# A reservoir scan with a mixture-of-experts feed-forward on one core: VectorE's items on both sides of the cubic, and three smaller moves

## The chip, the cores and the metric

One core of a Trainium2 chip. The metric is the device time of one execution in microseconds; before the change it was 349.04 us, the median of three runs (348.44 to 350.54).

## The reference, cut to what matters

A state (q, p) of 32 sequences by 256 neurons runs through 32 steps of a fourth-order Runge-Kutta rule; the q of every step then goes through a feed-forward layer with a router, 32 experts and a shared expert, and the input x is added:

```
def _derivative(q, p, drive, coupling, bias):
    i_couple = jnp.tanh(q) @ coupling.T
    dq = q - q ** 3 / 3.0 - p + drive + i_couple + bias
    dp = EPSILON * (q + ALPHA - BETA * p)
...
    q_next = q + DT / 6.0 * (dq1 + 2 * dq2 + 2 * dq3 + dq4)
    q_next = jnp.clip(q_next, -CLAMP, CLAMP)          # CLAMP = 20; p likewise
...
logits = x @ router_w;  topw, topi = lax.top_k(softmax(logits), 4);  topw /= sum(topw)
hmid = silu(x @ w_gate[e]) * (x @ w_up[e]);  routed = sum_e combine[e] * hmid @ w_down[e]
out = x_in + silu(x @ ws_gate) * (x @ ws_up) @ ws_down + routed
```

There are 32 sequences and 32 steps, so 1024 tokens of 256 values; 32 experts have 96 hidden columns each, the shared expert 512.

## The kernel before, in words

**The scan.** The state lies transposed, 128 neurons to the partitions, two halves of neurons by 32 sequences in the free dimension (128x64 tiles). A step has four stages (k = 0 to 3), and four steps make a chunk of 16 stages; there are eight chunks. In a stage the argument y (for k = 0 the clamped q of the step before, q_new) goes to ScalarE, which makes th_hi (tanh in 16 bits), th (tanh in 32 bits) and sq (the square), and then scaled copies of y (lines 506 to 533). GpSimd makes th_lo = th - th_hi (L428). TensorE multiplies the coupling matrix, split in two 16-bit parts, with th_hi (L849 to L852) and, once th_lo is there, with th_lo (L854, L855), in two halves; this is "the coupling". VectorE makes cubic from sq and y (L639), base from cubic and the linear rest (L663), and from the coupling in PSUM and base the next y (L675) or, in the fourth stage, q_raw (L678) and, clamped, q_new (L683). So each stage is one round through ScalarE, GpSimd, TensorE and VectorE. The second state p is handled aside: in the fourth stage VectorE makes p_raw (L653) and p_now (L667), ScalarE four scaled copies of p_now (L515), GpSimd d_less_p and p_part (L418, L420), and at the first stage of the next step x_first (L433, which needs q_new) ahead of th_lo, and mixed behind it (L438).

**The feed-forward.** The four steps of a chunk give 128 tokens, and their feed-forward runs beside the scan of the next chunk, with its last part ("the lag") beside the chunk after that. The hidden columns are cut in seven groups of 512. For a group TensorE makes six gate and six up projections (L862, "unit"), ScalarE the silu (L566), VectorE the products (L757, one per expert piece), ScalarE the 16-bit high half (L573, "high"), VectorE the low half in two pieces (L767, "low"), the SP queue a transposing DMA (L386), and TensorE four down pairs (L899, L901). At a chunk's end VectorE adds the result to x in two pieces ("finish", L773, L776), and SP sends it out. The router is eleven small links on VectorE ("route"), with a tanh of ScalarE in between (L577); its logits are four 32-bit matmuls (L835).

**What sets the order.** Every engine's program is written out by hand, stage by stage, and runs in order; semaphores join them. Which feed-forward items stand in which stage is set before the program is written: MATRIX spreads TensorE's units evenly over the columns, and place() puts each VectorE and ScalarE item into the first stage with room, VectorE's room being 1180 columns, of which products, low halves and links take a planned number. In a stage VectorE issues first the pieces of weight splitting (L697; in the first three chunks only), then the feed-forward items, then cubic, the linear rest and base (before_coupling), then y (after_coupling). TensorE issues the coupling and then the stage's units. ScalarE issues tanh, the scaled copies, then splitting and silu or high, and in the fourth stage the copies of p_now last. The logits stand ahead of the coupling of a chunk's first stage, inside couple(), and lie in the same PSUM bank as the coupling (ps_scan), so the coupling of the second stage waits until the router's second link, a MAX8 (L710), has read them. In the first chunk x is transposed and scaled into the drive, one part per stage in the last seven stages (drive_of, x_transposed), and VectorE copies the next chunk's drive after the 15th stage (L691).

The three chunks in front are written out, the fourth to the eighth run as a loop, and a ninth has only the feed-forward.

Of the kernel before, what the change touches and what calls it, by code (L numbers as in the profile page):

```python
# [18 lines left out]
ALU = mybir.AluOpType  # L19
# [50 lines left out]
def build(nc, x, cond, coupling, bias, router_w, w_gate, w_up, w_down, ws_gate, ws_up, ws_down, out):  # L70
    ctx = ExitStack()
    with ctx:
# [86 lines left out]
        ps_scan = pb("ps_scan", [P, GC])  # L159
        ps_logit = ps_scan[:, SW:SW + E]  # L160
        ps_coupled = ps_scan[:, 0:SW].rearrange("p (n b) -> p n b", n=NH)
# [144 lines left out]
        for link, i in enumerate(ROUTE_AT):  # L306
            VECTOR[i].append(("route", link, 0))
            vector_load[i] += 90
        VECTOR_ROOM, SCALAR_ROOM = 1180, 1220

# [173 lines left out]
        def _(act):  # L484
# [21 lines left out]
            def tanh(c, s, k):  # L506
                act.wait_ge(y_ok, c * STG + 4 * s + k + 1)
                nc.scalar.activation(th_hi[:, :, :], arg(s, k), ACT.Tanh).then_inc(th_hi_ok, 1)  # L508
                nc.scalar.activation(th[:, :, :], arg(s, k), ACT.Tanh).then_inc(th_ok, 1)  # L509
                nc.scalar.activation(sq[:, :, :], arg(s, k), ACT.Square).then_inc(sq_ok, 1)  # L510
# [76 lines left out]
            def chunk(c, scan, ffn, pieces, before=True):  # L587
                for i in range(STG):
                    s, k = i // 4, i % 4
                    if scan:  # L590
                        tanh(c, s, k)
                        if first(c) and i == 0:
                            drive_of(0)
                            p_scaled(0)
                        y_scaled(c, s, k)
                        if k == 0 and s > 0:
                            q_high(c, s - 1)
# [5 lines left out]
                    for piece in pieces[i]:  # L603
                        split_high(piece)
                    if scan and not ffn and i > STG - NC:
                        drive_of(i - (STG - NC))
                    if ffn and before:
                        ffn_work(c - 2, SCALAR[i + STG])
                    if ffn:
                        ffn_work(c - 1, SCALAR[i])  # L610
                    if scan and k == 3:
                        p_scaled(c * SPC + s + 1)

# [11 lines left out]
        def _(dve):  # L625
# [8 lines left out]
                in1=coup_hi[:, :, :], op0=ALU.mult, op1=ALU.subtract).then_inc(coup_lo_ok, 1)  # L634

            def before_coupling(c, s, k):
                n, done = c * STG + 4 * s + k, c * SPC + s
# [8 lines left out]
                elif k == 2:  # L646
                    dve.wait_ge(y3_by_ok, 2 * done + 1)
                    dve.wait_ge(mixed2_ok, done + 1)
                    stt(out=x_last[:, :, :], in0=mixed2[:, 0, :, :], scalar=1 / 3, in1=y3_by[:, 0, :, :],
                        op0=ALU.mult, op1=ALU.add).then_inc(x_last_ok, 1)  # L650
                elif k == 3:
                    dve.wait_ge(p_most_ok, done + 1)
                    stt(out=p_raw[:, :, :], in0=arg(s, 3), scalar=NEXT_Y4, in1=p_most[:, :, :],  # L653
                        op0=ALU.mult, op1=ALU.add).then_inc(p_raw_ok, 1)
                dve.wait_ge(cubic_ok, n + 1)
# [4 lines left out]
                elif k == 3:  # L660
# [3 lines left out]
                    op0=ALU.mult, op1=ALU.add).then_inc(base_ok, 1)  # L664
                if k == 3:
                    dve.wait_ge(p_raw_ok, done + 1)
                    ts(p_now[:, :, :], p_raw[:, :, :], (CLAMP - PSHIFT) * DT / 2, (-CLAMP - PSHIFT) * DT / 2,  # L667
                       ALU.min, ALU.max).then_inc(p_now_ok, 1)

# [119 lines left out]
            def chunk(c, scan, ffn, pieces, before=True):  # L789
                for i in range(STG):  # L790
                    s, k = i // 4, i % 4

                    for piece in pieces[i]:
                        split_low(piece)
                    for n in range(max(len(VECTOR[i]), len(VECTOR[i + STG]))):

                        if ffn and before:
                            ffn_work(c - 2, VECTOR[i + STG][n:n + 1])
                        if ffn:
                            ffn_work(c - 1, VECTOR[i][n:n + 1])  # L800
                    if scan:
                        before_coupling(c, s, k)
                    if scan:
                        after_coupling(c, s, k)
# [14 lines left out]
        def _(pe):  # L819
# [12 lines left out]

            def logits(f):
                for n in range(NH):
                    last = mm(ps_logit, q_new[:, n, :, :].rearrange("p s b -> p (s b)"), router[:, n, :],  # L835
                              start=(n == 0), stop=(n == NH - 1))
                last.then_inc(logit_mm, 1)

            def couple(c, s, k, route):
                n = c * STG + 4 * s + k  # L840
                pe.wait_ge(th_hi_ok, n + 1)
                if route == "logits":
                    logits(c - 1)
                elif route == "picked":
                    pe.wait_ge(route_step, LINKS * (c - 1) + 2)
                for m in range(NH):
# [59 lines left out]
            def chunk(c, scan, ffn, before=True):  # L906
# [3 lines left out]
                for i in range(STG):  # L910
                    s, k = i // 4, i % 4
                    if scan and not ffn and i > STG - NC:
                        x_transposed(i - (STG - NC))
                    if scan:
                        couple(c, s, k, {ROUTE_PICK - 1: "logits", ROUTE_PICK: "picked"}.get(i) if ffn else None)
                    elif ffn and i == ROUTE_PICK - 1:
                        pe.wait_ge(y_ok, NC * STG + 1)
                        logits(c - 1)
                    if ffn and before:
# [60 lines left out]
```

## Time and profile before

| what | value |
|---|---|
| median of the runs | 349.04 us (348.44 to 350.54, 3 runs) |
| the profiled execution, its own time | 348.73 us |
| its span in the profile | 346.6 us |
| TensorE matmul busy | 287.8 us (83%) |
| VectorE busy | 262.1 us (76%) |
| ScalarE busy | 227.3 us (66%) |
| GpSimd busy | 141.1 us (41%) |
| mean granted TensorE clock | 0.994 |
| bytes moved by DMA | 28.41 MB |

The busy times overlap each other, since the engines run side by side. A matmul's end is modelled, so a matmul's duration is longer than the distance to the next one's start. The profiled execution lies 0.31 us under the median; its time is 2.1 us longer than its span, for what lies around the span.

### The profile page before, as it was taken

Reading aid. Unit: us, or ns where it says so; the run is one execution under the profiler, and the core shown is the slowest. Engines: PE = TensorE matmul, PEld = TensorE weight load, DVE = VectorE, ACT = ScalarE, POOL = GpSimd, SP = SyncE. Lnnn points to the kernel's source line nnn. Section 1 sums busy time; section 2 is a strip of 40 time slices with the busy share of each in tenths; the row PEclk is TensorE's granted clock in tenths of the full one; section 3 lists DMA queues with packets and bytes.
Section 4 is the critical chain, followed back from the end, with each engine's and each line's share of the span. In section 5 each row is a group of like instructions: output and inputs, shape, how many; then the busy total and the mean of one; then the engine's idle time right before and its main releaser. Section 6 shows DMA issues by size and latency. Waiting matters only on the chain.

```text
span 346.6 us, 9659 instructions
## 1 busy us (share of the span) xinstructions
PE 287.8 (83%) x2711; PEld 158.7 (46%) x2711; DVE 262.1 (76%) x1137; ACT 227.3 (66%) x1022; POOL 141.1 (41%) x364
## 2 busy tenths in 40 slices
PE   3345477678798989998999989998999899999994
PEld 2222233344355545554455545554555445554442
DVE  1687679987989859876887788786887698776450
ACT  5789776986677676766667667665775767653220
POOL 3554345553235444443445335443444444410000
PEclk9999999999989999999999999999999999999999
DMA  6997670503532222412333233323332133154353
GB/s 158 249 250 189 195 241 11 147 0 99 86 62 47 50 44 58 63 38 46 61 61 61 45 61 61 61 45 61 61 61 42 34 66 67 32 71 83 61 86 67
DMA packets 83324, 28.41 MB, mean 82 GB/s; under 512 B 76866, under 2 KB 82788, under 8 KB 83300
## 3 DMA queue, kind: packets, MB, share of 16 engines
q1 hardware_dynamic: 83300, 28.13, 39.6%
q8 instruction: 11, 0.18, 0.2%
q14 instruction: 13, 0.11, 0.1%
HBM read 12.39 MB, written 1.05 MB: 39 GB/s over the span
## 4 chain that ended last, share of the span: by engine, by line
issue 48%; POOL 20%; PE 13%; DVE 9%; ACT 4%; POOLq 2%; DMA 2%; SPq 1%; DVEq 0%; ACTq 0%
POOL th_lo L428 7%; PE ps_gate L862 4%; PE ps_up L862 3%; POOL mixed L442 3%; PE ps_out L899 3%; POOL d_less_p L418 3%; POOL p_most L446 2%; POOL q_lo L460 2%; DVE wg_lo L697 2%; PE ps_out L901 2%; DVE wu_lo L697 1%; POOL p_part L420 1%; DMA hidT<-hid 1%; POOL mixed L438 1%; DVE cubic L639 1%
## 5 line engine op out<-in xcount | busy, mean ns | idle before, releaser
L428 POOL TENSOR_TENSOR th_lo<-th,th_hi 128x64 f16<-128x64 f32 x128 | 44.3, 346 | 100.5 <-ACT th L509 100.5
L899 PE MATMUL ps_out<-wd,hidT 128*128 128x512 f16 x224 | 77.5, 380 | 0.8 <-DMA hidT<-hid 0.8
L757 DVE SCALAR_TENSOR_TENSOR hid<-ps_up,comb,silu 128x96 f32<-128x96 f32 (+2 forms) x288 | 68.8, 298 | 6.6 <-issue 3.3
L854 PE MATMUL ps_scan<-th_lo,coup_hi 128*128 128x32 f16 x256 | 43.1, 182 | 25.9 <-POOL th_lo L428 25.7
L901 PE MATMUL ps_out<-wd,hidT 128*128 128x256 f16 x224 | 61.2, 273 | 0.0
L849 PE MATMUL ps_scan<-th_hi,coup_hi 128*128 128x32 f16 x256 | 44.8, 182 | 19.2 <-ACT th_hi L508 13.5
L508 ACT ACTIVATE th_hi<-y 128x64 f16<-128x64 f32 x96 | 24.3, 253 | 53.2 <-DVE y L675 52.1
L767 DVE TENSOR_TENSOR hid<-hid 128x256 f16<-128x256 f32 x112 | 44.6, 430 | 12.5 <-ACT hid L573 12.4
L566 ACT ACTIVATE silu<-ps_gate 128x512 f32<-128x512 f32 x56 | 32.6, 582 | 24.0 <-PE ps_gate L862 24.0
L849 PEld LDWEIGHTS ps_scan<-th_hi,coup_hi 128*128 128x128 f16 x256 | 25.7, 100 | 44.2 <-ACT th_hi L508 26.3
L850 PE MATMUL ps_scan<-th_hi,coup_hi 128*128 128x32 f16 x256 | 43.9, 178 | 0.0
L852 PE MATMUL ps_scan<-th_hi,coup_lo 128*128 128x32 f16 x256 | 43.9, 178 | 0.0
L851 PE MATMUL ps_scan<-th_hi,coup_lo 128*128 128x32 f16 x256 | 43.8, 178 | 0.0
L862 PE MATMUL ps_gate<-wg_hi,tok_hi 128*128 128x512 f16 x112 | 42.8, 382 | 1.0 <-ACT tok_lo L549 1.0
L862 PE MATMUL ps_up<-wu_hi,tok_lo 128*128 128x512 f16 x112 | 42.9, 383 | 0.0
L862 PE MATMUL ps_gate<-wg_lo,tok_hi 128*128 128x512 f16 x112 | 42.9, 383 | 0.0
L862 PE MATMUL ps_up<-wu_hi,tok_hi 128*128 128x512 f16 x112 | 42.8, 382 | 0.0
L862 PE MATMUL ps_gate<-wg_hi,tok_lo 128*128 128x512 f16 x112 | 42.8, 382 | 0.0
L862 PE MATMUL ps_up<-wu_lo,tok_hi 128*128 128x512 f16 x112 | 42.7, 381 | 0.0
L855 PE MATMUL ps_scan<-th_lo,coup_hi 128*128 128x32 f16 x256 | 42.2, 178 | 0.0
L854 PEld LDWEIGHTS ps_scan<-th_lo,coup_hi 128*128 128x128 f16 x256 | 24.7, 97 | 32.1 <-POOL th_lo L428 31.5
L573 ACT ACTIVATE hid<-hid 128x512 f16<-128x512 f32 x56 | 34.3, 615 | 4.8 <-DVE hid L757 4.8
(104 smaller groups left out, 725.7 us busy)
## 6 DMA issues: line engine op xcount, KB each, us to landing
stage_g<-in_L_ffn_w_gate_dram SPq DMA_DIRECT2D x8, 384.0 KB, 5.9
stage_u<-in_L_ffn_w_up_dram SPq DMA_DIRECT2D x8, 384.0 KB, 6.4
stage_d<-in_L_ffn_w_down_dram SPq DMA_DIRECT2D x4, 768.0 KB, 6.8
out_dram<-x_tok SPq DMA_DIRECT2D x32, 32.0 KB, 1.6
x_tok<-in_x_dram SPq DMA_DIRECT2D x4, 224.0 KB, 6.1
hidT<-hid SPq DMA_TRANSPOSE x56, 3.1
stage_g<-in_L_ffn_ws_gate_dram SPq DMA_DIRECT2D x2, 256.0 KB, 3.1
stage_u<-in_L_ffn_ws_up_dram SPq DMA_DIRECT2D x2, 256.0 KB, 3.0
```

What stands on the lines that cost most here:

```text
L428: tt(th_lo[:, :, :], th[:, :, :], th_hi[:, :, :], sub).then_inc(th_lo_ok, 1)
L757: last = stt(out=hid[:, g % HS, a:b], in0=up_bank(g)[:, a:b], scalar=CSCALE if e is None else comb[:, e:e + 1], in1=silu_slot(g)[:, a:b], ...
L767: tt(hid16[:, g, 1, half], hid[:, g % HS, half], hid16[:, g, 0, half], ALU.subtract).then_inc(hlo_ok, 1)
L849: mm(acc, coup_hi[:, 0, to], th_hi[:, 0, :], start=True, stop=False)
L850: mm(acc, coup_hi[:, 1, to], th_hi[:, 1, :], start=False, stop=False)
L851: mm(acc, coup_lo[:, 0, to], th_hi[:, 0, :], start=False, stop=False)
L852: mm(acc, coup_lo[:, 1, to], th_hi[:, 1, :], start=False, stop=False)
L854: mm(acc, coup_hi[:, 0, to], th_lo[:, 0, :], start=False, stop=False)
L855: last = mm(acc, coup_hi[:, 1, to], th_lo[:, 1, :], start=False, stop=True)
L862: return mm(ps[:, :], tok[:, n, :], w[:, n, g * GC:(g + 1) * GC], start=(i == 0), stop=(i == 3 * NH - 1))
L899: mm(ps_out[:, :], hidT[:, g, i, :], wd[:, tile, :, :].rearrange("p a h -> p (a h)"), start=(g == 0 and i == 0), stop=False, skip_group_ch ...
L901: last = mm(ps_out[:, H:2 * H], hidT[:, g, GT + i, :], wd[:, tile, 0, :], start=False, stop=final, skip_group_check=True)
```

## The change

Five places are edited. (1) VectorE's feed-forward items of a stage are cut in two: items up to 600 planned columns stay ahead of cubic, the others stand between base and y; of several splitting pieces in a stage the first stays ahead and the others follow base. The planner's room for VectorE is 1280 columns instead of 1180. (2) p_raw and p_now are the first operations of VectorE in the fourth stage, and ScalarE's four copies of p_now come right after the square of that stage. (3) In the first stage of a step th_hi and th are taken of q_raw, unclamped, and the square of q_new. (4) The logits have their own PSUM bank, stand behind the coupling of the chunk's first stage, and the coupling of the second stage no longer waits for the router's links. (5) In the first chunk each part of the drive is transposed and scaled one stage earlier.

```
-        ps_logit = ps_scan[:, SW:SW + E]
+        ps_logit = pb("ps_logit", [P, GC])[:, 0:E]
...
-        VECTOR_ROOM, SCALAR_ROOM = 1180, 1220
+        VECTOR_ROOM, SCALAR_ROOM = 1280, 1220
+        EARLY = 600
+        def vector_columns(item):
+            kind, g, j = item
+            return {"route": 100, "product": 200, "low": 320, "finish": 320}[kind]
...   # ScalarE
             def tanh(c, s, k):
-                act.wait_ge(y_ok, c * STG + 4 * s + k + 1)
-                nc.scalar.activation(th_hi[:, :, :], arg(s, k), ACT.Tanh).then_inc(th_hi_ok, 1)
-                nc.scalar.activation(th[:, :, :], arg(s, k), ACT.Tanh).then_inc(th_ok, 1)
+                n, of = c * STG + 4 * s + k, arg(s, k)
+                if k == 0 and not (first(c) and s == 0):
+                    act.wait_ge(raw_ok, c * SPC + s)
+                    of = q_raw[:, :, :]
+                else:
+                    act.wait_ge(y_ok, n + 1)
+                nc.scalar.activation(th_hi[:, :, :], of, ACT.Tanh).then_inc(th_hi_ok, 1)
+                nc.scalar.activation(th[:, :, :], of, ACT.Tanh).then_inc(th_ok, 1)
+                if k == 0:
+                    act.wait_ge(y_ok, n + 1)
                 nc.scalar.activation(sq[:, :, :], arg(s, k), ACT.Square).then_inc(sq_ok, 1)
...   # ScalarE, a stage
                         y_scaled(c, s, k)
+                        if k == 3:
+                            p_scaled(c * SPC + s + 1)
...
-                    if scan and not ffn and i > STG - NC:
-                        drive_of(i - (STG - NC))
+                    if scan and not ffn and STG - NC <= i < STG - 1:
+                        drive_of(i + 1 - (STG - NC))
...
-                    if scan and k == 3:
-                        p_scaled(c * SPC + s + 1)
...   # VectorE; the same two operations leave before_coupling
+            def p_next(c, s):
+                done = c * SPC + s
+                dve.wait_ge(p_most_ok, done + 1)
+                dve.wait_ge(y_ok, 4 * done + 4)
+                stt(out=p_raw[:, :, :], in0=arg(s, 3), scalar=NEXT_Y4, in1=p_most[:, :, :],
+                    op0=ALU.mult, op1=ALU.add).then_inc(p_raw_ok, 1)
+                dve.wait_ge(p_raw_ok, done + 1)
+                ts(p_now[:, :, :], p_raw[:, :, :], (CLAMP - PSHIFT) * DT / 2, (-CLAMP - PSHIFT) * DT / 2,
+                   ALU.min, ALU.max).then_inc(p_now_ok, 1)
...   # VectorE, a stage
-                    for piece in pieces[i]:
+                    if scan and k == 3:
+                        p_next(c, s)
+                    early = pieces[i][:1]
+                    for piece in early:
                         split_low(piece)
+                    columns = 600 * len(early)
+                    late = []
                     for n in range(max(len(VECTOR[i]), len(VECTOR[i + STG]))):
-                        if ffn and before:
-                            ffn_work(c - 2, VECTOR[i + STG][n:n + 1])
-                        if ffn:
-                            ffn_work(c - 1, VECTOR[i][n:n + 1])
+                        for f, held, here in ((c - 2, VECTOR[i + STG], ffn and before), (c - 1, VECTOR[i], ffn)):
+                            if not here or n >= len(held):
+                                continue
+                            columns += vector_columns(held[n])
+                            if columns > EARLY and scan:
+                                late.append((f, held[n]))
+                            else:
+                                ffn_work(f, held[n:n + 1])
                     if scan:
                         before_coupling(c, s, k)
+                    for piece in pieces[i][1:]:
+                        split_low(piece)
+                    for f, item in late:
+                        ffn_work(f, [item])
                     if scan:
                         after_coupling(c, s, k)
...   # TensorE
             def logits(f):
+                if not first(f):
+                    pe.wait_ge(route_step, LINKS * (f - 1) + 2)
...
-                if route == "logits":
-                    logits(c - 1)
-                elif route == "picked":
-                    pe.wait_ge(route_step, LINKS * (c - 1) + 2)
...
-                    if scan and not ffn and i > STG - NC:
-                        x_transposed(i - (STG - NC))
+                    if scan and not ffn and STG - NC <= i < STG - 1:
+                        x_transposed(i + 1 - (STG - NC))
                     if scan:
-                        couple(c, s, k, {ROUTE_PICK - 1: "logits", ROUTE_PICK: "picked"}.get(i) if ffn else None)
-                    elif ffn and i == ROUTE_PICK - 1:
+                        couple(c, s, k)
+                    elif ffn and i == 0:
                         pe.wait_ge(y_ok, NC * STG + 1)
+                    if ffn and i == 0:
                         logits(c - 1)
```

## Rows read from the trace of the kernel before

**Rows 1.** Busy us of each engine by window: chunks 1 to 3, and one loop chunk.

```profile
core 0: us, PE busy (x) PEld busy (x) DVE busy (x) ACT busy (x) POOL busy (x), PEclk, DMA share, GB/s
5.06:41.56 36.50, 15.21 (x209) 9.38 (x208) 24.88 (x82) 29.50 (x133) 17.99 (x43) 1.00 1.05 235
41.56:81.00 39.44, 28.52 (x283) 14.71 (x284) 35.19 (x136) 30.25 (x129) 19.83 (x44) 1.00 0.30 88
81.00:121.67 40.67, 35.48 (x337) 19.36 (x335) 34.40 (x146) 28.74 (x127) 17.93 (x44) 0.96 0.38 74
...
231.59:268.15 36.56, 34.00 (x338) 19.00 (x336) 29.35 (x140) 24.99 (x121) 16.57 (x44) 1.00 0.28 54
```

**Rows 2.** Waits in that loop chunk: waiter <- releaser, us, times, longest.

```profile
DVE y L675 <- PE ps_scan L855: 2.0, 6, 0.4
...
DVE hid L767 <- ACT hid L573: 1.2, 1, 1.2
...
PE ps_scan L849 <- DVE top L710: 0.9, 1, 0.9
```

**Rows 3.** Timeline, third stage of that chunk: start, us, engine, line, operation.

```profile
237.39 0.38 PE L862 MATMUL ps_gate<-wg_hi,tok_lo 128*128 128x512 f16 x1
...
237.94 0.23 DVE L675 SCALAR_TENSOR_TENSOR y<-ps_scan,base 128x64 f32<-128x64 f32 x1
...
239.12 0.18 PE L849 MATMUL ps_scan<-th_hi,coup_hi 128*128 128x32 f16 x1
...
239.42 0.38 PE L899 MATMUL ps_out<-wd,hidT 128*128 128x512 f16 x1
...
239.74 0.38 PE L899 MATMUL ps_out<-wd,hidT 128*128 128x512 f16 x1
...
240.79 0.22 DVE L675 SCALAR_TENSOR_TENSOR y<-ps_scan,base 128x64 f32<-128x64 f32 x1
```

**Rows 4.** Timeline of the tenth stage, the shortest round of that chunk.

```profile
253.77 0.22 DVE L675 SCALAR_TENSOR_TENSOR y<-ps_scan,base 128x64 f32<-128x64 f32 x1
...
253.91 0.75 DVE L767 TENSOR_TENSOR hid<-hid 128x256 f16<-128x256 f32 x2
...
254.03 0.26 ACT L508 ACTIVATE th_hi<-y 128x64 f16<-128x64 f32 x1 [0.86 <-DVE y L675]
...
254.51 0.32 POOL L428 TENSOR_TENSOR th_lo<-th,th_hi 128x64 f16<-128x64 f32 x1 [0.94 <-ACT th L509]
...
254.61 0.30 DVE L639 SCALAR_TENSOR_TENSOR cubic<-sq,y 128x64 f32<-128x64 f32 x1
...
254.88 0.19 PE L854 MATMUL ps_scan<-th_lo,coup_hi 128*128 128x32 f16 x1 [0.17 <-POOL th_lo L428]
...
254.97 0.21 DVE L663 SCALAR_TENSOR_TENSOR base<-cubic,mixed 128x64 f32<-128x64 f32 x1
...
255.35 0.23 DVE L675 SCALAR_TENSOR_TENSOR y<-ps_scan,base 128x64 f32<-128x64 f32 x1 [0.17 <-PE ps_scan L855]
```

**Rows 5.** Timeline, the turn from the fourth stage to the fifth.

```profile
242.36 0.22 DVE L678 SCALAR_TENSOR_TENSOR q_raw<-ps_scan,base 128x64 f32<-128x64 f32 x1
...
242.62 0.26 DVE L683 TENSOR_SCALAR q_new<-q_raw 128x64 f32<-128x64 f32 x1
...
242.99 1.38 DVE L757 SCALAR_TENSOR_TENSOR hid<-ps_up,comb,silu 128x96 f32<-128x96 f32 x6
243.07 0.24 ACT L508 ACTIVATE th_hi<-q_new 128x64 f16<-128x64 f32 x1
...
244.06 0.31 POOL L428 TENSOR_TENSOR th_lo<-th,th_hi 128x64 f16<-128x64 f32 x1
...
244.62 0.54 DVE L663 SCALAR_TENSOR_TENSOR base<-cubic,x_first 128x64 f32<-128x64 f32 x1
```

**Rows 6.** Timeline, the end of the first chunk, and the tail's last wait.

```profile
39.96 0.29 DVE L691 COPY drive_now<-drive 128x256 f32<-128x256 f32 x1 [2.01 <-ACT drive L503]
...
338.36 0.39 PE L899 MATMUL ps_out<-wd,hidT 128*128 128x512 f16 x1 [0.82 <-DMA hidT<-hid]
```

More of the change, by code:

```diff
@@ L650, in before_coupling @@
                         op0=ALU.mult, op1=ALU.add).then_inc(x_last_ok, 1)
[L651 to L654, printed above, removed]
                 dve.wait_ge(cubic_ok, n + 1)
@@ L664, in before_coupling @@
                     op0=ALU.mult, op1=ALU.add).then_inc(base_ok, 1)
[L665 to L668, printed above, removed]
             def after_coupling(c, s, k):
@@ L837, in logits, with couple @@
                 last.then_inc(logit_mm, 1)
-            def couple(c, s, k, route):
+            def couple(c, s, k):
                 n = c * STG + 4 * s + k
                 pe.wait_ge(th_hi_ok, n + 1)
-                if route == "logits":
-                    logits(c - 1)
-                elif route == "picked":
-                    pe.wait_ge(route_step, LINKS * (c - 1) + 2)
                 for m in range(NH):
```

## The prediction

> **What bounds the kernel now.** First the busy time by chunk [rows 1]: a chunk in the loop takes 36.56 us, with TensorE busy 34.00, VectorE 29.35 and ScalarE 24.99. No engine is full, so what matters is the order inside a stage. Then who waits for whom in that chunk [rows 2]: VectorE stands 2.0 us for the coupling and 1.2 us for ScalarE's high half, and TensorE 0.9 us for VectorE's MAX8, because the logits share the coupling's bank. TensorE's real need is read from starts, since modelled durations overlap [rows 3]: eight projections lie between 237.39 and the coupling at 239.12, 0.216 each; the coupling takes 0.30 (to 239.42), a down pair 0.32 (to 239.74). The code gives a chunk 84 projections, 28 pairs, 16 couplings and four logit matmuls (about 0.5, an estimate: four small matmuls in two weight passes, longer than a coupling): 18.1 + 9.0 + 4.8 + 0.5, about **32.5 us**, a floor 4 us under today's chunk. The granted clock is 1.00 there [rows 1] and I let it stay.
>
> Last, the chain of a stage in which nothing else is late [rows 4]: y at 253.77, th_hi 254.03, th_lo 254.51, the first th_lo matmul 254.88, the next y 255.35: 1.58 us. Four such stages are 6.3, TensorE's work is 8.1 per step, so TensorE need not stand at all if each y comes early enough. Behind the first th_lo matmul lie about 0.2 of its own coupling, a mean 1.72 of projections and pairs, and 0.1 of the next coupling: 2.02. The next th_lo matmul may start 1.11 after y (254.88 less 253.77), and y comes at the earliest 0.47 after its own (255.35 less 254.88): y has 2.02 - 1.11 - 0.47 = **0.44 us of slack** in a stage. That is what the change can use.
>
> **The change, part by part.** The turn of a step: q_raw at 242.36 to th_hi at 243.07 is 0.71 [rows 5], because ScalarE waits for p_now, makes four copies of it, and only then takes tanh of the clamped q. With p_now first in the fourth stage, the copies lie beside VectorE's items, and tanh waits for q_raw alone: 0.26, as after any y [rows 4]. GpSimd still wants the clamped q for x_first, ahead of th_lo. q_new starts 0.26 after q_raw [rows 5]; for x_first behind it and th_lo behind that I estimate 0.28 each, about an operation of GpSimd in rows 4: th_lo 0.82 after q_raw where it was 1.70 (244.06 less 242.36), so the chain gains 0.9 at such a turn. The price: p_raw and p_now now depend on each other at the head of the stage, 0.26 + 0.26 + 0.13 from y, where they stood between other small operations at about 0.135 each: 0.38 more of VectorE in each of 32 fourth stages. The slack above covers it; without slack it is on the path.
>
> Logits in their own bank: the 0.9 us goes [rows 2]; the four logit matmuls move from ahead of the coupling to behind it, and are in TensorE's sum already. VectorE's first route item then waits for them up to 0.1.
>
> The planner with 1280 columns, worked out from the code: high 4 moves from the lag's first stage to the chunk's last, ahead of silu 6, and low 4 to the lag's first, so that the 1.2 us wait at the second stage goes [rows 2]. All counts of items are unchanged.
>
> Early and late items: 600 columns stay ahead of the cubic, the rest run between base and y. Six products take 1.38 [rows 5], some 0.22 each with overlap; all stood ahead of cubic and base, now three do, and three run while TensorE couples. VectorE's work per stage is equal, but y stands behind the late list. This costs nothing if the coupling is later still; otherwise all of the list's 0.2 to 1.0 us.
>
> Stage by stage with these durations, VectorE stays within the slack in 12 of 16; four stages add to the floor. The first: silu 6 must wait for gate 6 and holds up the tanh behind it, 0.2. The third keeps the router's chain through ScalarE, 2.85 from y to y [rows 3], and 2.85 - 2.02 - 0.44 = 0.4 is not absorbed; the fourth, with route items and p_next, just keeps step. In the fifth and ninth, six products meet GpSimd's mixed: base took 0.54 there [rows 5] against 0.21 elsewhere [rows 4], so y comes about 2.45 after q_raw; the stage before is 0.3 late already, and 2.45 + 0.3 - 2.02 - 0.44 = 0.25 is left, twice. The chunk: 32.5 + 0.2 + 0.4 + 0.5 = **33.6**, bounds 32.5 and 36.6 (the floor and today). Five chunks: 5 x 2.96 = 14.8 less.
>
> On that collision the Trainium skill, "SBUF — State Buffer", section "Who interferes with whom", says that a VectorE operation with two SBUF inputs and a GpSimd operation that reads SBUF exclude each other for their whole length. By this rule the late low halves, which read two SBUF tiles, would stand behind GpSimd's operations much oftener than a base does today; that is rival A. The 0.54 beside 0.21 agrees with it.
>
> Chunks 1 to 3 also carry the weight splitting [rows 1]. In the third VectorE is busy 34.40 of 40.67: at most its 6 of waits can go, and p_next takes 1.5 back; between 0 and 4.5 the later chunks are the nearest rows, I take 2.0 less. In the second (35.19 of 39.44) 0.8 less. In the first ScalarE is busy 29.50 of 36.50 and splits behind every tanh, so a turn's gain is taken back by the next split and by p_next, but for the last drive, now transposed one stage earlier: VectorE waited 2.01 for it [rows 6]; a split and the drive still lie ahead of it on ScalarE, so some 0.8 stays: 1.2 less. Bounds for the three together: 0 and 7.
>
> Tail: TensorE stands 0.82 for the transposed tile of group 4 [rows 6]; with high 4 ahead of silu 6 that tile starts earlier, and group 5's is late next: 0.5 less, bounds 0 and 1. Nothing is moved past a DMA on SP's queue, and the transposes keep their order; POOL's order is the same. Tanh of the unclamped q adds no instruction.
>
> Sum, against the profiled execution (348.73: the span of 346.6 and 2.1 around it, 0.3 under the median): 348.73 - 14.8 - 2.0 - 0.8 - 1.2 - 0.5 = 329.4, **329 us**.
>
> **The rivals.** A, VectorE becomes the bound: late lists and collisions with GpSimd use up the slack, and the chunk ends at 35.0. For it, the stretched base [rows 5]; against it, nothing is stretched in rows 4. 5 x 1.56 + 1.0 + 0.8 + 0.5 = 10.1 less: 338.5. B, the floor is reached, and the first three chunks and the tail gain nearly their bounds: 5 x 4.06 + 6.5 + 1 = 27.8 less: 321. C, slower: the wait for the square falls empty. Cubic starts 0.84 after y [rows 4], which two low halves (0.70 and 0.14 ahead of them) fill exactly today; with one early and one late, 0.35 - 0.13 = 0.22 is new VectorE time in four stages of a chunk, and p_next's 0.38 in four more: 2.4 per chunk, with only the 1.2 for the high half given back, 8 x 1.2 = 9.6 slower: 358. It decides from the point where VectorE, not TensorE, ends last in those stages; today y waits for TensorE in six stages of the chunk [rows 2], which speaks against it. D, no effect: TensorE has bubbles at each coupling, 16 of 0.2, that the order of VectorE doesn't touch; the true floor is then 36 and the time 347. Against it, in rows 3 the coupling and the pairs follow without a gap.
>
> **Chances.** Forecast (325 to 333) 0.52, A 0.26, B 0.12, D 0.06, C 0.04. The range, 320 to 340, takes in the forecast, most of A and of B. About 1%, 3.5 us, is the least that can be told from no change: faster 0.91, same 0.05, slower 0.04.
>
> **What would show it.** In the changed profile: chunks in the loop 33 to 34 us long; th_hi 0.26 after q_raw; no wait of TensorE for MAX8 and none of VectorE for the high half in the second stage; TensorE's starts back to back but for the four stages named. Wrong, if TensorE stands for th_lo in most stages (A), if VectorE stands for the square with items left behind it (C), or if the first three chunks move by more than 7.

## The result, and the profile after

343.51 us (343.02 to 344.15) against 349.02, the median of four executions of the kernel before: 0.9844 of the time before, interval 0.9819 to 0.987. It is faster, by 5.5 us where 20 were forecast, and the time lies outside the range of 320 to 340. The span fell from 346.6 to 341.6 us.

The page first: busy us of each engine with its share of the span, and the chain of work that ended last; the third line is the chain of the kernel before.

```profile
PE 289.7 (85%) x2711; PEld 159.5 (47%) x2711; DVE 275.5 (81%) x1137; ACT 229.1 (67%) x1022; POOL 152.4 (45%) x364
...
DVE 38%; issue 19%; PE 17%; ACT 15%; POOL 5%; DMA 1%; DVEq 1%; SPq 1%; POOLq 0%; ACTq 0%
...
issue 48%; POOL 20%; PE 13%; DVE 9%; ACT 4%; POOLq 2%; DMA 2%; SPq 1%; DVEq 0%; ACTq 0%
```

VectorE runs the same 1137 instructions and is busy 13 us longer than before, GpSimd 11 us with the same 364. Nothing was added for either; so operations of theirs take longer, or overlap each other less. And the chain now runs through VectorE more than through any other engine. Next the same windows as [rows 1], the first three chunks, a loop chunk and the last feed-forward (us of the window, busy us of each engine):

```profile
5.00:41.17 36.17, 15.23 (x209) 9.38 (x208) 25.92 (x81) 30.33 (x137) 21.48 (x45) 1.00 1.06 237
41.17:81.96 40.79, 30.26 (x285) 15.01 (x286) 36.66 (x138) 31.34 (x131) 20.39 (x44) 1.00 0.29 86
81.96:121.62 39.66, 35.18 (x338) 19.62 (x337) 36.39 (x147) 28.98 (x128) 19.90 (x45) 1.00 0.47 75
...
193.21:228.99 35.78, 34.12 (x338) 19.07 (x337) 31.24 (x139) 25.18 (x121) 17.68 (x44) 1.00 0.29 55
...
301.01:341.60 40.59, 36.32 (x195) 18.68 (x193) 20.57 (x85) 10.59 (x20) 0.48 (x1) 0.97 0.39 74
```

The loop chunk is 35.78 us instead of 36.56, where 33.6 was forecast; VectorE's busy time in it is 31.24 instead of 29.35. The third chunk ends at 121.62, where it ended at 121.67: the forecast had 4.0 less. The waits of that loop chunk answer [rows 2] (us in total, times, longest):

```profile
POOL x_first L438 <- DVE q_new L697: 2.0, 2, 1.1
...
DVE cubic L661 <- ACT sq L522: 1.6, 6, 0.4
PE ps_scan L878 <- POOL th_lo L433: 1.4, 4, 0.6
```

The three waits of [rows 2], VectorE's for the coupling and for the high half and TensorE's for MAX8, are all gone, as they should be; VectorE no longer waits for TensorE's coupling because in that chunk it is always the later of the two. What fills its time is seen in the timeline of a step's turn, which answers [rows 5]:

```profile
202.46 0.22 DVE L692 SCALAR_TENSOR_TENSOR q_raw<-ps_scan,base 128x64 f32<-128x64 f32 x1
...
202.71 0.26 ACT L518 ACTIVATE th_hi<-q_raw 128x64 f16<-128x64 f32 x1
...
203.08 0.77 DVE L771 SCALAR_TENSOR_TENSOR hid<-ps_up,comb,silu 128x96 f32<-128x96 f32 x3 [0.16 <-issue]
...
203.28 0.31 POOL L433 TENSOR_TENSOR th_lo<-th,th_hi 128x64 f16<-128x64 f32 x1
...
203.76 0.22 DVE L661 SCALAR_TENSOR_TENSOR cubic<-sq,q_new 128x64 f32<-128x64 f32 x1
...
203.92 0.73 POOL L443 TENSOR_TENSOR mixed<-q_by,p_part 128x256 f32<-128x256 f32 x1 [0.34 <-ACT q_by L525]
...
204.11 0.62 DVE L681 SCALAR_TENSOR_TENSOR base<-cubic,x_first 128x64 f32<-128x64 f32 x1
...
204.65 0.69 DVE L771 SCALAR_TENSOR_TENSOR hid<-ps_up,comb,silu 128x96 f32<-128x96 f32 x3
205.27 0.21 DVE L689 SCALAR_TENSOR_TENSOR y<-ps_scan,base 128x64 f32<-128x64 f32 x1
```

The chain's side of the forecast is there: th_hi 0.25 after q_raw, th_lo 0.82 after it. But base, issued at 204.11 while GpSimd's mixed runs, ends at 204.73, just behind mixed (203.92 + 0.73 = 204.65); three late products follow, and y comes 2.81 after q_raw, though th_lo was ready to be coupled more than a microsecond earlier. All bases of the loop chunk (nanoseconds: shortest, median, longest of each kind), then those of the first and fourth stages before the change:

```profile
L681 DVE SCALAR_TENSOR_TENSOR base<-cubic,x_first x4: 225/645/781, 194.8 to 221.5; 128x64 f32<-128x64 f32 x4
L681 DVE SCALAR_TENSOR_TENSOR base<-cubic,mixed x4: 210/211/211, 197.2 to 223.0; 128x64 f32<-128x64 f32 x4
...
L681 DVE SCALAR_TENSOR_TENSOR base<-cubic,x_last x4: 225/362/533, 202.2 to 228.1; 128x64 f32<-128x64 f32 x4
...
L663 DVE SCALAR_TENSOR_TENSOR base<-cubic,x_first x4: 224/310/541, 233.8 to 261.1; 128x64 f32<-128x64 f32 x4
...
L663 DVE SCALAR_TENSOR_TENSOR base<-cubic,x_last x4: 219/220/220, 242.1 to 267.9; 128x64 f32<-128x64 f32 x4
```

In three of the four first stages base meets mixed, and in two of the four fourth stages it meets p_part; in the second and third stages it meets neither and takes its 0.21. Beside the base at 204.11 these are the four stretched ones, in the first, ninth, twelfth and sixteenth stages of the chunk:

```profile
194.66 0.73 POOL L443 TENSOR_TENSOR mixed<-q_by,p_part 128x256 f32<-128x256 f32 x1
194.80 0.67 DVE L681 SCALAR_TENSOR_TENSOR base<-cubic,x_first 128x64 f32<-128x64 f32 x1
...
212.54 0.73 POOL L443 TENSOR_TENSOR mixed<-q_by,p_part 128x256 f32<-128x256 f32 x1 [0.34 <-ACT q_by L525]
212.56 0.78 DVE L681 SCALAR_TENSOR_TENSOR base<-cubic,x_first 128x64 f32<-128x64 f32 x1
...
219.09 0.62 POOL L425 TENSOR_TENSOR p_part<-drive_now,p_by 128x192 f32<-128x192 f32 x1 [0.20 <-ACT p_part L525]
219.29 0.50 DVE L681 SCALAR_TENSOR_TENSOR base<-cubic,x_last 128x64 f32<-128x64 f32 x1
...
227.94 0.59 POOL L425 TENSOR_TENSOR p_part<-drive_now,p_by 128x192 f32<-128x192 f32 x1 [0.27 <-ACT p_part L525]
228.08 0.53 DVE L681 SCALAR_TENSOR_TENSOR base<-cubic,x_last 128x64 f32<-128x64 f32 x1
```

All five end 0.07 to 0.08 us behind the GpSimd operation that began before them, and together they are 2.0 us longer than a base that meets nothing.

### The profile page after: what moved, and what is told of

Same layout as the page of the kernel before. It is cut to its first block, busy times and chain, and to the rows that moved or that the text cites. A ratio compares the mean times of both kernels' runs of the same rounds, so it can differ in the third digit from the quotient of the medians.

```text
span 341.6 us, 9690 instructions
## 1 busy us (share of the span) xinstructions
PE 289.7 (85%) x2711; PEld 159.5 (47%) x2711; DVE 275.5 (81%) x1137; ACT 229.1 (67%) x1022; POOL 152.4 (45%) x364
## 4 chain that ended last, share of the span: by engine, by line
DVE 38%; issue 19%; PE 17%; ACT 15%; POOL 5%; DMA 1%; DVEq 1%; SPq 1%; POOLq 0%; ACTq 0%
DVE hid L771 12%; PE ps_gate L886 6%; DVE cubic L661 4%; DVE base L681 4%; PE ps_up L886 4%; DVE hid L781 3%; PE ps_out L923 3%; DVE y L689 3%; POOL th_lo L433 3%; ACT th_hi L518 2%; ACT sq L522 2%; DVE p_raw L652 2%; DVE q_raw L692 2%; ACT th L519 2%; ACT y_by L525 2%
## 5 line engine op out<-in xcount | busy, mean ns | idle before, releaser
L433 POOL TENSOR_TENSOR th_lo<-th,th_hi 128x64 f16<-128x64 f32 x128 | 46.1, 360 | 97.9 <-ACT th L519 97.9
L771 DVE SCALAR_TENSOR_TENSOR hid<-ps_up,comb,silu 128x96 f32<-128x96 f32 (+2 forms) x288 | 71.1, 296 | 8.4 <-issue 3.4
L873 PE MATMUL ps_scan<-th_hi,coup_hi 128*128 128x32 f16 x256 | 45.4, 182 | 17.1 <-ACT th_hi L518 16.6
L781 DVE TENSOR_TENSOR hid<-hid 128x256 f16<-128x256 f32 x112 | 50.9, 467 | 2.8 <-ACT hid L585 1.5
L873 PEld LDWEIGHTS ps_scan<-th_hi,coup_hi 128*128 128x128 f16 x256 | 25.0, 98 | 45.2 <-ACT th_hi L518 33.6
L874 PE MATMUL ps_scan<-th_hi,coup_hi 128*128 128x32 f16 x256 | 44.4, 178 | 0.0
L876 PE MATMUL ps_scan<-th_hi,coup_lo 128*128 128x32 f16 x256 | 44.3, 178 | 0.0
L875 PE MATMUL ps_scan<-th_hi,coup_lo 128*128 128x32 f16 x256 | 44.3, 178 | 0.0
L578 ACT ACTIVATE silu<-ps_gate 128x512 f32<-128x512 f32 x56 | 32.5, 580 | 14.9 <-PE ps_gate L886 13.9
```

The costliest lines, as they stand in the source:

```text
L433: tt(th_lo[:, :, :], th[:, :, :], th_hi[:, :, :], sub).then_inc(th_lo_ok, 1)
L771: last = stt(out=hid[:, g % HS, a:b], in0=up_bank(g)[:, a:b], scalar=CSCALE if e is None else comb[:, e:e + 1], in1=silu_slot(g)[:, a:b], ...
L781: tt(hid16[:, g, 1, half], hid[:, g % HS, half], hid16[:, g, 0, half], ALU.subtract).then_inc(hlo_ok, 1)
L873: mm(acc, coup_hi[:, 0, to], th_hi[:, 0, :], start=True, stop=False)
L874: mm(acc, coup_hi[:, 1, to], th_hi[:, 1, :], start=False, stop=False)
L875: mm(acc, coup_lo[:, 0, to], th_hi[:, 0, :], start=False, stop=False)
```

## The experiments

The theory that this suggests: VectorE became the bound because the change moved base forward onto GpSimd's two long operations (**collision**). The rivals: the late lists themselves hold y (**late lists**), and p_raw and p_now, one behind the other at the head of the stage, cost more than the turn gains (**serial head**). Where loop chunks are compared, they are the sixth or the seventh chunk, at a granted clock of 1.00 in every run. In the second chunk the clock was not the same: 0.92 on average in e2, e4, p1, p3b and c1 against 1.00 in the changed kernel. In c1 the rows show 0.51, the lower of the two levels (1.2 GHz) nearly throughout, from 56 to 58 us, after 2 us in which TensorE was busy 0.83; what makes it fall is not shown, since the changed kernel also has 2 us with 0.83 (from 50 to 52 us) and keeps 1.00. Executions of c1 and p1 with a mean clock of 0.99 or more took 342.1 to 342.6 us, the others 344.2 to 345.4: some 2 to 3 us of the longer ones belong to the clock, and not to the edit.

### e1: GpSimd's long operations held until base is done

```
                     pool.wait_ge(p_part_ok, done + 1)
+                    pool.wait_ge(base_ok, n + 1)
                     tt(mixed[...])
...
                 pool.wait_ge(p_by_ok, 4 * (done + 1))
+                if not (first(c) and s == 0):
+                    pool.wait_ge(base_ok, c * STG + 4 * s)
                 tt(p_part[...])
```

> The changed kernel, with GpSimd's mixed (first stage) and p_part (fourth stage) each held until VectorE's base of that stage is done, so that base meets neither. Theory (collision): base takes 0.5 to 0.8 us in 6 of 8 first and fourth stages of a loop chunk instead of 0.22, some 2.4 us of VectorE per chunk; without it base is back at 0.2 to 0.3, VectorE's busy time falls from 31.2 to about 29.5 and the loop chunk from 35.8 to about 34, the run to 333 to 337. Rival 1 (late lists: y stands behind the items moved behind base, whatever base takes) and rival 2 (p_next's serial head): base gets shorter but the chunk stays at 35.3 or more, 341 to 344.

Measured 338.89 us, 0.968 of before (0.9635 to 0.9724): every base at 0.21 to 0.23, VectorE's busy time 29.97, loop chunk 35.06. The rivals' limit of 341 is passed, but the chunk is a microsecond longer than the theory said: the second stage of the chunk took 2.66 where the change has 1.86. There q_lo stands on GpSimd behind the held mixed, and ScalarE's tok_lo and the next tanh behind q_lo. d1 below takes that up.

### e2: all items ahead of the cubic; e3: p where it was

```
-        EARLY = 600                          # e2
+        EARLY = 10 ** 9                      # and all splits ahead of the cubic
...
-                    if scan and k == 3:      # e3: p_raw behind the cubic, p_now behind base,
-                        p_next(c, s)         #     ScalarE's copies last in the stage
```

> The changed kernel with all of VectorE's feed-forward items and splits ahead of the cubic again, everything else as changed. Rival 1 (late lists cost): faster than the change, by up to 0.3 us in each of 13 stages, 336 to 341. Theory (collision): base then comes later than GpSimd's mixed, and the stretched bases of the first stages go, but the wait of the coupling comes back: 340 to 347. If the split is what gained the 1.6%, 347 to 350.

> The changed kernel with p_raw behind the cubic and p_now behind base again, and ScalarE's four copies of p_now last in the fourth stage, as before the change. Rival 2 (p_next's serial head costs 0.38 us in each of 32 fourth stages): faster, 333 to 340. Theory (collision): p_part no longer meets base of the fourth stage (about 0.6 us per chunk back) but the turn of a step waits for the copies again, 0.2 to 0.7 each: 342 to 350.

e2: 341.43 us (0.9758, 0.9713 to 0.9803), loop chunk 34.85, no base above 0.23. e3: 338.35 us (0.9672, 0.9627 to 0.9717), loop chunk 35.35, and the third chunk ends at 118.19. So undoing either of two parts of the change makes it faster. That looks like a proof of both rivals; c1 shows that it is not. In e2 it is now the cubic of three first stages that meets mixed (0.36 to 0.52 us).

### c1: both undone

> The changed kernel with both undone: all items ahead of the cubic, and p_raw, p_now and the copies of p_now where they were. What stays is the planner, the logits' bank, tanh of the unclamped q and the earlier drive. If the costs of the late lists (343.5 to 341.4) and of p's place (343.5 to 338.4) add up: 335 to 337. If both cost through the same collisions of base with GpSimd, only one can be had: 338 to 341.

343.28 us (0.9836, 0.979 to 0.9882), as slow as the change itself: neither range was right. In the loop, where the clock is the same, the four kernels stand like this:

| loop chunk, us | p last | p first |
|---|---|---|
| all items early | 35.76 (c1) | 34.85 (e2) |
| items cut in two | 35.35 (e3) | 35.78 (the change) |

p first gains 0.9 where items are all early, the cut gains 0.4 where p is last, and together they lose both. Neither part is bad in itself. With p first, p_part and mixed come early; with the cut, base comes early; of these four kernels only the change, with both, has bases of 0.5 us and more. With all items early it is the cubic, ahead of base, that falls on mixed, most of all in c1, and it had done so in the kernel before. The first pair of lines is the kernel before, the second c1:

```profile
252.57 0.72 POOL L438 TENSOR_TENSOR mixed<-q_by,p_part 128x256 f32<-128x256 f32 x1
252.70 0.68 DVE L639 SCALAR_TENSOR_TENSOR cubic<-sq,q_new 128x64 f32<-128x64 f32 x1
...
205.48 0.73 POOL L443 TENSOR_TENSOR mixed<-q_by,p_part 128x256 f32<-128x256 f32 x1
205.58 0.71 DVE L661 SCALAR_TENSOR_TENSOR cubic<-sq,q_new 128x64 f32<-128x64 f32 x1
```

### h1: the two GpSimd operations made short, no wait or order changed

```
-                tt(p_part[:, 0:3, :, :], d[:, None, :, :].to_broadcast([P, 3, NH, B]), p_by[:, :, :, :], sub)\
+                tt(p_part[:, 0:3, :, 0:2], d[:, None, :, 0:2].to_broadcast([P, 3, NH, 2]), p_by[:, :, :, 0:2], sub)\
...
-                    tt(mixed[:, :, :, :], q_by[:, :, :, :], p_part[:, :, :, :], add).then_inc(mixed_ok, 1)
+                    tt(mixed[:, :, :, 0:2], q_by[:, :, :, 0:2], p_part[:, :, :, 0:2], add).then_inc(mixed_ok, 1)
```

This kernel leaves out the two sums for 30 of the 32 sequences and sets them to zero once at its start, so it is of use as a measurement only.

> The changed kernel with GpSimd's mixed and p_part working on 2 of 32 sequences only (the other columns stay at zero), no wait or order changed, so that these two operations last 0.1 to 0.3 us instead of 0.6 to 0.7. Theory (collision by length): base is back at 0.2 to 0.35, VectorE's busy time falls by 1 us or more per loop chunk, loop chunk 34.0 to 34.8, run 333 to 337. Rival (base is late for the order of the change, not for GpSimd's length): loop chunk 35.4 or more, 341 to 344.

330.98 us (0.948, 0.944 to 0.9521), further than the theory went: 12.5 us less than the change, with nothing moved on VectorE. One loop chunk, its engines, the two short operations and its bases:

```profile
186.30:220.28 33.98, 33.34 (x338) 19.28 (x336) 29.38 (x139) 25.15 (x122) 14.32 (x44) 1.00 0.30 58
```

```profile
L425 POOL TENSOR_TENSOR p_part<-drive_now,p_by 128x12 f32<-128x12 f32 x4 | 1.1, 268 | 0.9 <-ACT p_part L528 0.9
L443 POOL TENSOR_TENSOR mixed<-q_by,p_part 128x16 f32<-128x16 f32 x4 | 0.9, 228 | 1.1 <-ACT q_by L528 1.1
```

```profile
L684 DVE SCALAR_TENSOR_TENSOR base<-cubic,x_first x4: 224/226/281, 187.9 to 213.1; 128x64 f32<-128x64 f32 x4
...
L684 DVE SCALAR_TENSOR_TENSOR base<-cubic,x_last x4: 224/225/226, 195.0 to 219.7; 128x64 f32<-128x64 f32 x4
```

VectorE is busy 29.38 instead of 31.24, base takes 0.23 instead of up to 0.78, and the chunk is 33.98 instead of 35.78: the same 1.8 us. Over the whole run VectorE is busy 263.6, against 275.5 in the change and 262.1 before. The third chunk ends at 118.15, so 3.5 us of what the front of the kernel had failed to give came back as well. There it is not mainly base: no first stage of the change has a stretched base in these three chunks, and three fourth stages have. VectorE is busy 2.95 us less there than in the change, of which the fourth stages' bases are about 1.0, the splits 1.4 and the low halves 0.5.

### p1, p2, p3b, p4 and e4: the parts one at a time

p1 is the kernel before with 1280 columns of room; p2 with the logits' bank; p3b with p first, tanh of q_raw, the earlier drive (which p first needs) and a wait of the logits for the clamped q; p4 with the cut into early and late. e4 is the changed kernel with 1180 columns. The wait in p3b is needed: th_hi of the unclamped q comes before q_new is written, and nothing else holds logits ahead of the coupling behind q_new (p3, without the wait, has no time).

> The kernel before with nothing changed but the planner's room for VectorE, 1280 columns instead of 1180. Theory (the planner's move of high 4 and low 4 carries the gain; the other parts of the change only pay for their own collisions): the 1.2 us wait of VectorE for the high half goes from each loop chunk, 338 to 343. Rival (the parts need each other: with p's copies and the logits where they were, TensorE and the turn end last): 346 to 350.

> The kernel before with the logits in their own bank and behind the coupling, and nothing else. Theory: TensorE's 0.9 us per loop chunk goes, but y of that stage then stands for VectorE, which waits 1.2 us for high 4 first, so little is seen: 345 to 349. Rival (each removed wait counts): 0.9 x 8 less, 341 to 343.

> The kernel before with the turn of the step as changed (p_raw and p_now first in the fourth stage, ScalarE's copies right after the square, tanh of the unclamped q) and the drive one stage earlier, which that order needs, and a wait of the logits for the clamped q; all items ahead of the cubic, the old planner, the old logits' bank. In loop chunks, with all items early and the new plan, p first gained 0.9 us (35.76 to 34.85), but the first three chunks lost. Theory: the same here, loop chunks 35.7, the first chunk longer by 1: 343 to 347. Rival (p's serial head costs more than the turn gains without the new plan): 349 to 353.

> The kernel before with only the cut of VectorE's items into early and late ones (600 columns), the old plan and all else old. With p last and the new plan the cut gained 0.4 us of a loop chunk and 3.4 in the first three. Theory: with p last it meets few of GpSimd's long operations, so it gains here too: loop chunk 36.1, run 342 to 346. Rival (late lists always delay y): 349 to 353.

> The changed kernel with the planner's room for VectorE at 1180 columns again, so that high 4 stands in the lag's first stage and low 4 in its second. The wait of VectorE for that high half (1.2 us per chunk before the change) comes back if its half was what had gained: 346 to 351. If VectorE is bound by its collisions elsewhere, a part of it is hidden: 343 to 347.

| kernel | us | of before, with interval | loop chunk |
|---|---|---|---|
| p1, planner alone | 343.90 | 0.9845 (0.979 to 0.99) | 35.44 |
| p2, logits alone | 348.58 | 1.002 (0.999 to 1.0049) | 36.55 |
| p3b, turn alone | 349.76 | 1.0015 (0.9994 to 1.0036) | 36.47 |
| p4, cut alone | 344.89 | 0.9881 (0.9824 to 0.9938) | 35.94 |
| e4, all but the planner | 349.34 | 0.9986 (0.9962 to 1.0009) | 36.71 |

p1 came out a little above its theory, p2 and p4 within it, e4 within the first of its two; p3b within its rival, its theory (343 to 347) fell. One number of room in the planner is worth as much as the whole change: without it the other four parts together give nothing measurable, though the cut alone gives some 4 us (p4), and with it they add nothing. The logits' 0.9 us wait of TensorE [rows 2] was worth nothing alone, because y of that stage stood for the high half at the same time.

### d1, f1 and g1: the change without its collisions

d1 is e1 with q_lo issued ahead of the held mixed. f1 also takes p_raw and p_now from the head of the stage and puts each behind an early item, and the router's fifth link, which waits for ScalarE's tanh, behind base. g1 is f1 with p at its old place in the three chunks with weight splitting.

```
+                    if s > 0:                                    # d1: GpSimd, ahead of mixed
+                        q_low(c, s - 1)
...
-                            if columns > EARLY and scan:         # f1: VectorE
+                            if (columns > EARLY or held[n][:2] == ("route", 5)) and scan:
                                 late.append((f, held[n]))
                             else:
                                 ffn_work(f, held[n:n + 1])
+                                if todo:                          # p_raw, then p_now
+                                    todo.pop(0)(c, s)
```

> The run with mixed and p_part held behind base (338.9), and q_lo issued ahead of mixed on GpSimd. In that run the chunk's second stage was 2.65 us where the change has 1.86, since q_lo stood behind the held mixed, and tok_lo and tanh of ScalarE behind it. Theory: that stage is back at 1.9, loop chunk 34.4, run 334 to 336. Rival (q_lo only trades places with base in its collision): 338 to 340.

> The same, and two more edits on VectorE: p_raw and p_now each behind an early item instead of one behind the other at the head of the fourth stage, so that neither waits for the result before it, and the router's fifth link (which waits 0.8 us for ScalarE's tanh) behind base. Theory: 0.25 us of each fourth stage and 0.5 us of each chunk's third stage go, loop chunk about 33.2, run 326 to 331. Rival (TensorE's own floor of 32.5 plus bubbles already bounds the run before it): no more than 1 us below it.

> The fastest run so far (330.6), with p_raw, p_now and the copies of p_now at their old places in the three chunks that carry the weight splitting, and at the new ones in the loop. There p last ended the third chunk at 118.2 us, p first at 120.5 to 121.6. Theory (the earlier p_part and mixed of GpSimd meet the 0.95 us splits of VectorE there): third chunk's end at 118, loop chunks 33.4, run 327.5 to 329. Rival (the difference came with the late lists alone): 330 to 331.5.

d1: 334.04 us (0.957, 0.953 to 0.9611), loop chunk 34.13, second stage 1.98, as the theory had it. f1: 330.57 us (0.9469, 0.9427 to 0.951), loop chunk 33.43, within its range. One loop chunk of f1, and the turn of a step in it:

```profile
187.78:221.21 33.43, 33.03 (x338) 19.08 (x337) 29.64 (x140) 25.05 (x122) 17.96 (x45) 1.00 0.31 59
```

```profile
196.14 0.59 POOL L427 TENSOR_TENSOR p_part<-drive_now,p_by 128x192 f32<-128x192 f32 x1 [0.23 <-DVE base L687]
196.23 0.23 DVE L698 SCALAR_TENSOR_TENSOR q_raw<-ps_scan,base 128x64 f32<-128x64 f32 x1 [0.23 <-PE ps_scan L890]
...
197.14 0.31 POOL L435 TENSOR_TENSOR th_lo<-th,th_hi 128x64 f16<-128x64 f32 x1
...
197.88 0.23 DVE L687 SCALAR_TENSOR_TENSOR base<-cubic,x_first 128x64 f32<-128x64 f32 x1
198.02 0.30 POOL L472 TENSOR_TENSOR q_lo<-q_new,q_hi 128x64 f16<-128x64 f32 x1 [0.58 <-ACT q_hi L554]
198.03 0.69 DVE L777 SCALAR_TENSOR_TENSOR hid<-ps_up,comb,silu 128x96 f32<-128x96 f32 x3
```

GpSimd's p_part now waits 0.23 for base, and runs beside q_raw, which reads PSUM; q_lo runs beside the products, which read PSUM too. q_raw waits for TensorE's coupling again. That is the picture that the forecast had.

g1: 329.23 us (0.9427, 0.9384 to 0.9469), just above its range, the fastest of all, by about 1 us. The third chunk ends at 118.62 instead of 120.45, though the first loop chunk gives 0.8 of it back (34.71 instead of 33.89).

## Why the prediction was wrong, point by point

**The mechanism of TensorE and the chain held.** The floor of 32.5 us and the slack of 0.44 per stage are not refuted: with the collisions of base away the loop chunk is 33.43 (f1), 33.98 with the change's own order (h1), against the 33.6 of the sum. th_hi and th_lo came 0.25 and 0.82 after q_raw, as worked out. The waits for MAX8 and the high half went. TensorE stood for th_lo in five of the 16 stages (2.0 us), not in most, so the sign that the prediction had set for rival A did not show.

**The step that failed is the price of the collision.** The prediction said that "VectorE stays within the slack in 12 of 16" and gave base's meeting with mixed 0.25 us in two stages, the fifth and ninth. It took 0.54 from a row of the order before [rows 5], so that y would come 2.45 after q_raw, without asking which other bases the change would move onto a GpSimd operation. In the two stages base took 0.62 and 0.78, and y came 2.81 and 2.87 after q_raw; and three more bases, of the first, twelfth and sixteenth stages, met mixed or p_part, which the sum had at nothing. That is 1.8 us per loop chunk, and with 3.5 us in the first three chunks, where splits and low halves were held too, 12.5 us of the 14.5 that were missed (h1 against the change). The stretched bases stand ahead of the late lists, so that each of them delays y. A slip is small beside it: 2.45 + 0.3 - 2.02 - 0.44 is 0.29, not 0.25.

**Rival A named the mechanism, and was also too small**: 35.0 for the loop chunk and 338.5 for the run, against 35.8 and 343.5. Its argument against itself, that nothing is stretched in rows 4, looked at a second stage, where base meets no long GpSimd operation in either kernel. The ninth stage, just ahead of it, has the cubic of 0.68 beside mixed that is shown at c1: the collision was there in the order before, on another operation. The rule of the Trainium skill, "SBUF — State Buffer", section "Who interferes with whom", that a VectorE operation with two SBUF inputs and a GpSimd operation reading SBUF exclude each other for their whole length, was the better guide: base at 204.11 ends 0.08 us behind the mixed that began before it, in h1 the base of that stage, with a mixed of 0.23, takes 0.22, and q_raw at 202.46, with one input in PSUM, keeps its 0.22 although p_part runs beside it from 202.19 to 202.87. The prediction's own sentence expected the late low halves to meet GpSimd much oftener than base; seven of the 14 were longer, but took only 0.48 to 0.54 instead of 0.41, while base was hit hardest.

**The parts.** That the kernel got faster was forecast, but not that one part would carry it: the planner alone gives as much (p1), and without it the rest gives nothing (e4); that the direction came out right owes as much to that part as to the account of the turn. The turn's gain of 0.9 us on the chain, at each of four turns of a chunk, was real and bought nothing alone (p3b); in c1 against e2 it gained 0.9 per loop chunk. p_now's cost at the head was priced at 0.38 and taken as covered by the slack; f1, which breaks up that head and moves the router's fifth link, is 0.7 shorter per loop chunk than d1, and the two were not told apart. The planner's 1.2 us per loop chunk came as 1.1 (p1). The logits' 0.9 bought nothing alone (p2). The front of the kernel was put at 4.0 less and gave 0.05; h1 and e3 gave 3.5 there, in different ways: e3 leaves mixed and p_part long, and there GpSimd's th_lo and x_first take 18.0 and 3.8 us in the front, instead of 20.8 and 6.0 in the change. The tail was put at 0.5 less and gave 1.3. Rivals B, C and D did not come: cubic does wait for the square in six stages, 1.6 us in all, as C said, but h1 has the same 1.6 and a chunk of 33.98, so it did not decide.

**Still open**: how much of the remaining 0.9 us between f1's loop chunk and the floor is bubbles of TensorE, and how p first costs the front another 1.8 us even with mixed and p_part held off (f1 against g1). The rows show at least a part of the second: with p_raw and p_now ahead of it, a split starts just before th_lo and holds it for its whole length. In the fourth stage of the third chunk of the change:

```profile
90.77 0.95 DVE L711 SCALAR_TENSOR_TENSOR wd<-stage_d,wd 128x768 f16<-128x768 f32 x1
90.81 1.08 POOL L433 TENSOR_TENSOR th_lo<-th,th_hi 128x64 f16<-128x64 f32 x1 [1.92 <-ACT th L519]
```

TensorE waits 0.82 there for th_lo. In the same stage th_lo takes 0.85 in f1 and 0.52 in g1; over the front its 48 take 21.2 and 18.8 us. The length of GpSimd's mixed of the second stage (0.46 to 0.72) was not varied.

## What to carry to other kernels

When a change moves an operation of VectorE with two SBUF inputs, or one of GpSimd, list what the other engine runs at the new time, and price the meeting at the whole rest of that operation, in every stage that the move touches and not only where today's profile shows it. A busy time that grows with an unchanged number of instructions is a mark of it; the timeline then shows which operations meet. And measure the parts of a compound change in twos: here two parts that each gained cancelled each other. Holding GpSimd's two operations back by a wait each, and issuing q_lo ahead of one of them, took 9.5 us off the change (d1), which itself had given 5.5.

## What the runs showed of the hardware

A base of 128x64 that is issued during a 0.73 us GpSimd addition of 128x256 takes 0.62 to 0.78 us instead of 0.22, and ends 0.07 to 0.08 us behind it; with that addition cut to 16 columns (0.23 us) it takes 0.22 to 0.28. It is so the other way round too: where base and p_part start within 0.01 us (202.20 and 210.81 of the change), base keeps its 0.23 and p_part takes 0.67 to 0.68 instead of 0.59, and th_lo behind a split of 0.95 takes 1.08 instead of 0.31.

Two VectorE operations of 128x64 of which the second needs the result of the first start 0.26 us apart (p_raw 200.93, p_now 201.19 in the change); where the one behind does not need the one ahead they start 0.13 to 0.14 apart, as in the kernel before from 241.84 on:

```profile
200.93 0.23 DVE L652 SCALAR_TENSOR_TENSOR p_raw<-y,p_most 128x64 f32<-128x64 f32 x1
201.19 0.20 DVE L655 TENSOR_SCALAR p_now<-p_raw 128x64 f32<-128x64 f32 x1
...
241.84 0.22 DVE L639 SCALAR_TENSOR_TENSOR cubic<-sq,y 128x64 f32<-128x64 f32 x1
241.97 0.22 DVE L653 SCALAR_TENSOR_TENSOR p_raw<-y,p_most 128x64 f32<-128x64 f32 x1
242.11 0.22 DVE L663 SCALAR_TENSOR_TENSOR base<-cubic,x_last 128x64 f32<-128x64 f32 x1
242.24 0.19 DVE L667 TENSOR_SCALAR p_now<-p_raw 128x64 f32<-128x64 f32 x1
```
